# A four-layer graph network on one core: degrees, tile bounds and edge slots found by counting in sorted stretches instead of a histogram and shifts

## The chip, the cores and the metric

The kernel runs on one core of a Trainium2 chip. The metric is the device time of one execution in microseconds. Five engines work side by side, each through its own list of instructions, and meet at semaphores: PE (matrix products), DVE (vector operations), ACT (activations), POOL (here it issues the indirect loads) and SP (here it issues all other transfers). The profile shows one execution.

## What is computed

3125 nodes with 256 features, 50,000 edges (`src`, `dst`), sorted by target `dst`. Four layers, each `x = x + layer(relu(layernorm(x)))`. Cut to what matters here, the first half of layer 0 is

```
deg  = segment_sum(ones, dst) + 1            # self loops counted in
dinv = rsqrt(deg)
xw   = relu(layernorm(x)) @ W1
agg  = segment_sum(xw[src] * dinv[src] * dinv[dst], dst)
x1   = relu(agg + self loop + b1)
```

Then follow an attention layer with one head over the same edges (second half of layer 0), a gated edge convolution on 64 edge features, a message convolution and an attention layer with eight heads. All use the same edges and targets.

## The kernel before, in words

Nodes stand in 26 tiles (NT) of 128 (P). A tile's edges, contiguous since targets are sorted, are cut into **steps** of 128 slots; there are 416 steps (STEPS), each of one tile. Step tables are kept as 104 rows of 4 (ROWS, QS). In each layer POOL gathers one row of a table in memory for each of the 128 slots of a step (`gather_rounds`, L701: one indirect load for a step, 416 in a phase, with the step's column of `srcI` as row numbers), and PE adds them up by a product with a one-hot matrix of local targets (L1202), which DVE builds from `dloc` (L1725) and adds to `acc` (L1736). In the first phase the ring of gathered steps holds 16; from the 17th on, a gather waits for the scatter that frees its place.

The **prologue** has to make, ahead of the first gather: the degree of each node, the tile bounds, the step tables (tile and first edge of each step), the sources `srcI` and local targets `dloc` of each slot, and the table `table_gcn` with rows `xw * dinv`. It goes like this.

- SP loads targets and sources as 98 rows x 4 x 128 (L444 to L448), then X, the first weights `w_b` (L458), all other weights (L459 to L475) and two blocks of edge features (L481). It then waits for `steps_known`.
- DVE makes a code `dst * 4096 + src` of each edge; PE transposes the codes to columns of 128 edges (L1125), `E_col`. DVE splits the targets into tile and place in the tile.
- **Layernorm statistics** of X on DVE (L384 to L401).
- **Histogram** (`hist`): 28 rounds of twice 7 columns. For each column DVE builds a one-hot of the place (L1594, 128x128 bf16), for each seven one of the tile (L1596), PE multiplies them (L1134), and DVE adds the counts (L1604). PE's order has one round of it ahead of each tile of the **node products** `xw` (`node_products`: transposes L1145, products L1162), by the argument `meanwhile`. ACT normalises rows, copies the transposes and copies the products to `acc`.
- Degree, tile totals (PE L1171), bounds (L1617 to L1633) and the step tables (L1636 to L1646, `steps_known`) on DVE. SP stores the step tables and loads them back (L506 to L509).
- Scaling of `acc` by `dinv` on DVE (L1660, 26 operations); SP stores two tiles at a time to `table_gcn` (`store_rows`, L515).
- **Shifts**: a tile's edges begin anywhere in a column, so for each tile DVE builds two matrices (`shift_build`, L1651), PE moves all 391 columns by them (L1186), and DVE copies the result to the tile's first step (L1674). Six passes over 128 x 416 (L1682 to L1689) give `srcI`, `dloc` and the segment codes; L1692 gives `slots_ready`.
- POOL waits for all stores of `table_gcn` and for `slots_ready`, then gathers.
- Beside the first gathers: products of weights with attention vectors (L1700), and a round trip of the segment codes through memory (SP L523, L526, L528, L532) that finds the first slot of each target (L1717 to L1721); one-hots and PE's first scatter (L1202) come behind it.

The order on each engine is written out by hand; what stands ahead of a wait on an engine is done first, and nothing overtakes it.

Of the kernel before, what the change touches and what calls it, by code (L numbers as in the profile page):

```python
# [7 lines left out]
I32 = mybir.dt.int32  # L8
# [26 lines left out]
EW = EC + ECOLS + 1  # L35
HB = 7
HROUNDS = EC // (2 * HB)
# [50 lines left out]
def gnn_four_layers(nc, x, src, dst, edge_attr, g1_w, g1_b, g2_w, g2_as, g2_ad, g2_b,  # L88
# [13 lines left out]
    with ctx:  # L102
# [9 lines left out]

        step_table = dram("step_table", (2, STEPS), I32)
# [68 lines left out]

        E_col = Q[:, 0:EW]
        slots = Q[:, 800:800 + EC + STEPS]
        code_rows = Q[0:EQR, 1700:1700 + QS * P].rearrange("p (q e) -> p q e", q=QS)
        dst_f = Q[0:EQR, 2300:2300 + QS * P].rearrange("p (q e) -> p q e", q=QS)
        src_f = Q[0:EQR, 2900:2900 + QS * P].rearrange("p (q e) -> p q e", q=QS)
        lo_f = Q[:, 3500:3500 + EC]
        hi_f = Q[:, 3900:3900 + EC]
        tmp_a = Q[:, 4300:4300 + STEPS]  # L190
        tmp_b = Q[:, 4720:4720 + STEPS]
        seg_rows = Q[0:ROWS, 5140:5140 + QS * P].rearrange("p (q e) -> p q e", q=QS)
        prev_rows = Q[0:ROWS, 5660:5660 + QS * P].rearrange("p (q e) -> p q e", q=QS)
        dloc_out = Q[0:ROWS, 2300:2300 + QS * P // 2].bitcast(BF16).rearrange("p (q e) -> p q e", q=QS)
        next_rows = Q[0:ROWS, 2900:2900 + QS * P].rearrange("p (q e) -> p q e", q=QS)
        edge_pad = Q[0:1, 6176:6176 + P]
        step_i = Q[0:ROWS, 6304:6304 + QS].bitcast(I32)
        step_f = Q[0:ROWS, 6308:6308 + 4 * QS].rearrange("p (a q) -> p a q", a=4)
        step_out = Q[0:ROWS, 6324:6324 + 2 * QS].bitcast(I32).rearrange("p (a q) -> p a q", a=2)
        Hf = H[:, :, :].rearrange("p t c -> p (t c)")  # L200
        dst_i = Hf[0:EQR, 0:512].bitcast(I32).rearrange("p (q e) -> p q e", q=QS)
        src_i = Hf[0:EQR, 512:1024].bitcast(I32).rearrange("p (q e) -> p q e", q=QS)
        col_i = Hf[:, 1024:1024 + EC].bitcast(I32)
        col_j = Hf[:, 1420:1420 + EC].bitcast(I32)
        slot_i = Hf[:, 1820:1820 + STEPS].bitcast(I32)
        jB = Hf[:, 2240:2240 + STEPS].bitcast(I32)
        oh_lo = Hf[:, 2660:2660 + HB * P].bitcast(BF16).rearrange("p (b c n) -> p b c n", b=2, c=HB)
        oh_hi = Hf[:, 3556:3556 + HB * NT].bitcast(BF16).rearrange("p (b c n) -> p b c n", b=2, c=HB)
        indic = Hf[0:ROWS, 3740:3740 + 2 * QS * NT].rearrange("p (a q n) -> p a q n", a=2, q=QS)
        shift = Hf[:, 3948:3948 + 4 * P].rearrange("p (k a n) -> p k a n", k=2, a=2)  # L210
        diff = Hf[:, 4460:4460 + P]
        att_vec = Hf[:, 4588:4588 + 4 * D].rearrange("p (v d) -> p v d", v=4)
        att_tmp = Hf[:, 5612:5612 + D]
# [53 lines left out]
        codes_T = sem("codes_T")  # L267
        hist_oh = sem("hist_oh")
        hist_mm = sem("hist_mm")
        hist_add = sem("hist_add")  # L270
        counts = sem("counts")
        totals = sem("totals")
        deg_ready = sem("deg_ready")
        dinv_ready = sem("dinv_ready")
        tiles_known = sem("tiles_known")
# [3 lines left out]
        shift_ready = sem("shift_ready")  # L279
        shifted = sem("shifted")  # L280
        slots_copied = sem("slots_copied")
        slots_ready = sem("slots_ready")
        seg_ready = sem("seg_ready")
        seg_T = sem("seg_T")
# [155 lines left out]
        def _(sp):  # L440
            sp.wait_ge(pads_set, 4)
# [17 lines left out]
            sp.dma_start(w_c[:, :, 0:D], blocks(g2_w)).then_inc(prep("w_in"), 16)  # L459
# [17 lines left out]
            def rbf_load(m, b, space, reused):  # L477

                if reused:
# [19 lines left out]

            for b in range(2):  # L500
                rbf_load(0, b, early_space, False)

            sp.wait_ge(steps_known, 1)
            with nc.allow_non_contiguous_dma(reason="416 step entries"):
                for a in range(2):
# [1815 lines left out]
```

## Time and profile before

| What | us |
|---|---|
| runs: median (lowest to highest of 3) | 3337.71 (3337.32 to 3344.67) |
| the profiled execution's own time | 3339.99 |
| its span in the trace | 3337.9 |
| busy in the span: PE | 2454.6 (74%) |
| DVE | 2304.8 (69%) |
| POOL | 2139.5 (64%) |
| ACT | 1424.9 (43%) |

The span runs from the first instruction to the last in the trace; the own time is what the same execution took for the device. A timeline row gives the start in us, the duration, engine and line, the operation, the shape and, in brackets, the idle time of the engine before it and what ended that.

### The profile page before, as it was taken

How to read it: one execution, taken by the hardware profiler on the slowest of the kernel's cores; microseconds unless marked ns; L12 is line 12 of the kernel's file. 1: busy time of each engine (PE TensorE's matmuls, PEld its weight loads, DVE VectorE, ACT ScalarE, POOL GpSimd, SP SyncE). 2: the span in 40 equal slices, each digit the busy share in tenths (PEclk: the TensorE clock that was granted, in tenths of full speed). 3: DMA queues.
4: the chain of work that ended last, by engine and by line, in shares of the span. 5: the costliest groups of instructions: out<-in, count | busy, mean ns of one | idle time of the engine just before them, and what ended most of it. 6: DMA issues, size and time to landing. Idle time of an engine off the chain costs nothing. (4 is left out here: it accounts for less than half of the span.)

```text
span 3337.9 us, 56075 instructions
## 1 busy us (share of the span) xinstructions
PE 2454.6 (74%) x10702; PEld 1722.5 (52%) x10703; DVE 2304.8 (69%) x7150; ACT 1424.9 (43%) x2917; POOL 2139.5 (64%) x2233
## 2 busy tenths in 40 slices
PE   4679999983656566488888888888888737666771
PEld 3446666652434344366666677666666524444440
DVE  8766666653666667766666654777777638888888
ACT  2112222222333333666666545444444536555551
POOL 0067777737777774677777704777775367777764
PEclk9789999996777877699999999999999967778775
DMA  3145555544444444488888813444444034444441
GB/s 94 47 127 175 172 172 167 173 113 120 129 127 127 127 127 85 158 263 261 262 264 263 231 13 127 131 130 127 128 127 97 30 116 139 136 135 136 134 80 39
DMA packets 239478, 467.91 MB, mean 140 GB/s; under 512 B 50380, under 2 KB 150243, under 8 KB 239332
## 3 DMA queue, kind: packets, MB, share of 16 engines
q0 software_dynamic: 99840, 274.68, 30.4%
q1 hardware_dynamic: 139492, 191.79, 17.0%
q14 instruction: 116, 0.95, 0.1%
q8 instruction: 30, 0.49, 0.1%
HBM read 394.00 MB, written 72.28 MB: 140 GB/s over the span
## 5 line engine op out<-in xcount | busy, mean ns | idle before, releaser
L1736 DVE TENSOR_TENSOR acc<-acc,psum 128x256 f32 (+2 forms) x2080 | 875.1, 421 | 385.4 <-PE psum L1202 260.1
L1202 PE MATMUL psum<-G,onehot 128*128 128x256 f32 x2496 | 773.5, 405 | 147.1 <-DVE acc L1736 125.4
L1202 PEld LDWEIGHTS psum<-G,onehot 128*128 128x128 f32 x2496 | 429.1, 191 | 379.0 <-DVE acc L1736 282.3
L701 POOL DMA_INDIRECT G<-table_gcn,srcI x416 | 394.4, 948 | 306.6 <-DVEq L1692 176.7
L701 POOL DMA_INDIRECT G<-table_msg,srcI x416 | 395.7, 951 | 172.4 <-issue 87.1
L701 POOL DMA_INDIRECT G<-table_gate,srcI x416 | 407.1, 979 | 146.4 <-issue 90.9
L1499 PE MATMUL psum<-Q,H 128*128 x832 | 213.6, 403 | 32.6 <-ACT H L1049 32.4
L1069 ACT ACTIVATE G<-G 128x1024 f32<-128x1024 f32 x104 | 109.9, 1057 | 268.3 <-DVE G L2223 268.3
L896 ACT ACTIVATE HT<-HT 128x512 f32<-128x512 f32 x104 | 65.5, 630 | 367.2 <-DVE HT L1745 367.2
L1234 PE MATMUL psum<-w_gate,HT 128*128 128x256 f32 x832 | 219.3, 387 | 0.0
L1356 PE MATMUL psum<-G,onehot 128*128 128x258 f32 (+1 forms) x576 | 208.5, 504 | 5.5 <-DVE acc L1736 2.4
L1499 PEld LDWEIGHTS psum<-Q,H 128*128 128x128 f32 x832 | 164.6, 201 | 66.4 <-issue 43.3
L2159 DVE SCALAR_TENSOR_TENSOR G<-H,G 128x256 f32<-128x256 f32 x416 | 175.6, 423 | 33.0 <-issue 16.6
L1234 PE MATMUL psum<-w_gate,Q 128*128 128x256 f32 x736 | 190.0, 381 | 0.0
L2223 DVE TENSOR_TENSOR G<-G,psum 128x512 f32<-128x512 f32 x208 | 137.9, 683 | 59.1 <-PE psum L1499 53.7
L701 POOL DMA_INDIRECT G<-table_heads,srcI x144 | 137.7, 957 | 60.8 <-issue 29.8
L1234 PEld LDWEIGHTS psum<-w_gate,HT 128*128 128x128 f32 x832 | 155.9, 192 | 37.6 <-issue 18.3
L701 POOL DMA_INDIRECT HT<-table_gat,srcI x144 | 142.8, 992 | 43.9 <-issue 31.7
L701 POOL DMA_INDIRECT G<-table_gat,srcI x144 | 141.9, 985 | 44.1 <-issue 31.9
L701 POOL DMA_INDIRECT HT<-table_heads,srcI x144 | 139.0, 966 | 44.2 <-issue 33.8
L1745 DVE TENSOR_TENSOR Q<-psum,b_gate 128x512 f32<-128x512 f32 x92 | 63.6, 692 | 132.6 <-PE psum L1234 132.6
L701 POOL DMA_INDIRECT Q<-table_gat,srcI x128 | 128.8, 1006 | 39.0 <-issue 30.5
(321 smaller groups left out, 5122.8 us busy)
## 6 DMA issues: line engine op xcount, KB each, us to landing
H<-gate_rows SPq DMA_DIRECT2D x416, 128.0 KB
gate_rows<-HT SPq DMA_DIRECT2D x52, 512.0 KB, 3.4
HT<-dloc_rows SPq DMA_DIRECT2D x52, 512.0 KB
gate_rows<-Q SPq DMA_DIRECT2D x46, 512.0 KB, 3.5
H<-dloc_rows SPq DMA_DIRECT2D x26, 512.0 KB
HT<-in_edge_attr SPq DMA_DIRECT2D x52, 128.0 KB
G<-table_gcn,srcI POOLq DMA_INDIRECT x416
G<-table_gate,srcI POOLq DMA_INDIRECT x416
```

The costliest lines, as they stand in the source:

```text
L701: pool.indirect_dma_start(out=places[b][:, k, 0:width], out_offset=None, in_=table, in_offset=bass.IndirectOffsetOnAxis(ap=srcI[:, step:st ...
L896: nc.scalar.activation(space.gates[b][:, 2 * j:2 * j + 2, :], space.gates[b][:, 2 * j:2 * j + 2, :], ACT.Tanh, scale=0.5).then_inc(gate("g ...
L1069: nc.scalar.activation(G[:, 4 * q:4 * q + 4, 0:D], G[:, 4 * q:4 * q + 4, 0:D], ACT.Relu).then_inc(g3("relu"), 1)
L1202: nc.tensor.matmul(banks[4 + k % 2][:, 0:D], onehot[:, k, :], G[:, k, 0:D], start=True, stop=True).then_inc(ph("mm"), 1)
L1234: nc.tensor.matmul(place, space.hidden[b][:, h, k % 2, k // 2 * P:(k // 2 + 1) * P], w_gate[:, h, :], start=h == 0, stop=h == 1).then_inc( ...
L1356: nc.tensor.matmul(banks[sums[(ROUND * b + k) % len(sums)]][:, 0:D + w], onehot_b[(2 * b + k // GROUP) % RING][:, k % GROUP, :], G_b[b][:, ...
L1499: nc.tensor.matmul(banks[k // 2][:, (k % 2) * D:(k % 2 + 1) * D], onehotT_msg[:, 4 * q + k, :], Q[:, bass.ds(tile_of[4 * q + k] * D, D)], ...
L1736: nc.vector.tensor_tensor(acc[:, bass.ds(reg, 1), 0:width], acc[:, bass.ds(reg, 1), 0:width], banks[sums_in[k % len(sums_in)]][:, 0:width] ...
L1745: nc.vector.tensor_tensor(space.gates[b][:, 2 * j:2 * j + 2, :], banks[3].rearrange("p (k d) -> p k d", k=2), b_gate[:, :].unsqueeze(1).br ...
L2159: nc.vector.scalar_tensor_tensor(out=r, in0=gate_in[:, 4 * q + k, :], scalar=1.0, in1=r, op0=ALU.add, op1=ALU.mult).then_inc(gate("gated"), 1)
L2223: nc.vector.tensor_tensor(r, r, banks[k // 2].rearrange("p (k d) -> p k d", k=2), ALU.add).then_inc(g3("sum"), 1)
```

## The change

Nothing after the prologue is edited. Since targets are sorted, the number of edges whose target is below n is a position in the list, and it is found in two steps. Line numbers in this section are those of the changed kernel.

- **Places.** SP loads every 250th target first of all (200 words, L447); PE spreads them to all partitions (L1152). DVE counts for the start of each tile (L1578 to L1581) and for each node (`node_places`, four parts of 7, 6, 7 and 6 tiles, L1587 to L1591) how many of the 200 are below it, which names a stretch of 250 targets.
- **Rows.** POOL loads that stretch: one indirect load for the 26 tiles (L722), and one for each tile's 128 nodes (L727, 26 loads of 128 x 250).
- **Counts.** DVE counts in the tiles' stretches (L1602 to L1605, behind the statistics), PE spreads the result (L1182), and bounds and steps follow (L1622 to L1648) before the node products are done. Then `node_counts` does so for the nodes in two halves (L1616 to L1619). PE takes the difference of neighbouring nodes with two small products (L1186), which gives the degrees.
- **Slots.** The codes are stored to memory as one flat list (L490), and POOL loads 128 codes from each step's first edge with four indirect loads (L733). DVE splits them in rows (L1663 to L1670), PE transposes them to columns (L1189, L1192), DVE copies `srcI` and `dloc` (L1682, L1685).
- Gone: the transposed codes, the histogram, the totals, the shifts, the transposes of the segment codes back to rows, the load of the step table to all partitions (L509 of before). `node_products` has nothing between its tiles.
- On SP the other weights stand behind the wait for `steps_known` and the step tables.

```diff
 @block.sync
+            sp.dma_start(lasts_i[:, :], dst[0:E].rearrange("(o r e) -> o r e", o=1, e=LONG)[:, :, LONG - 1]).then_inc(lasts_in, 16)
             sp.wait_ge(pads_set, 4)
...
             sp.dma_start(w_b[:, :, :], blocks(g1_w)).then_inc(weights_in, 16)
+            sp.wait_ge(codes, 1)
+            sp.dma_start(codes_flat.rearrange("(q p e) -> p q e", p=EQR, e=P), code_i).then_inc(codes_stored, 16)
+            sp.wait_ge(steps_known, 1)
...
 @block.gpsimd
+            pool.wait_ge(places_ready, 1)
+            pool.indirect_dma_start(out=tile_rows_i, out_offset=None, in_=targets_flat,
+                                    in_offset=bass.IndirectOffsetOnAxis(ap=tile_at, axis=0)).then_inc(rows_in, 16)
+            for part, (lo, hi) in enumerate(PARTS):
+                pool.wait_ge(places_ready, part + 2)
+                for t in range(lo, hi):
+                    pool.indirect_dma_start(out=long_rows[t // HALF][:, t % HALF, :], out_offset=None, in_=targets_flat,
+                                            in_offset=bass.IndirectOffsetOnAxis(ap=long_i[:, t:t + 1], axis=0)
+                                            ).then_inc(node_rows_in[t // HALF], 16)
+            pool.wait_ge(codes_stored, 16)
+            pool.wait_ge(steps_known, 1)
+            for q in range(QS):
+                pool.indirect_dma_start(out=slot_codes[:, q, :], out_offset=None, in_=codes_flat.rearrange("(n o) -> n o", o=1),
+                                        in_offset=bass.IndirectOffsetOnAxis(ap=step_out[:, 1, q:q + 1], axis=0)
+                                        ).then_inc(rows_in, 16)
+            pool.wait_ge(spread_in, 4)
             pool.wait_ge(*n0.at("stored", 16 * PAIRS))
             pool.wait_ge(slots_ready, 1)
             gather_rounds(g0, table_gcn, D, 4, fours)
...
 @block.tensor
-            ahead = HROUNDS - NT
-            for it in range(ahead):
-                hist(it, it == 0)
-            node_products(n0, w_b, D, "h", ("row",), lambda t: hist(t + ahead, False))
...
-            rounds(pe, shift_pair, PAIRS)
+            pe.wait_ge(spread_in, 2)
+            nc.tensor.matmul(banks[1][:, 0:NT], tile_ones, ident[0:NT, 0:NT], start=True, stop=True).then_inc(spread, 1)
+            node_products(n0, w_b, D, "h", ("row",))
+            pe.wait_ge(spread_in, 4)
+            for a in range(2):
+                nc.tensor.matmul(banks[0][:, 0:NT], up[:, a, :], before[:, a:a + NT], start=a == 0, stop=a == 1).then_inc(spread, 1)
...
 @block.vector
+            def node_places(part, lo, hi):
+                n = hi - lo
+                some = less[:, 0:n * LONGS].rearrange("p (t r) -> p t r", t=n)
+                seq.done(nc.vector.tensor_tensor(some, banks[0][:, 0:LONGS].unsqueeze(1).broadcast_to([P, n, LONGS]),
+                                                 node_id[:, lo:hi].unsqueeze(2).broadcast_to([P, n, LONGS]), ALU.is_lt))
+                seq.done(nc.vector.reduce_sum(long_f[:, lo:hi], some, X_AXIS))
...
+            node_counts(0)
+            node_counts(1)
+            dve.wait_ge(spread_in, 4)
+            dve.wait_ge(spread, 4)
+            seq.done(nc.vector.tensor_tensor(tb[:, CNT, :], banks[0][:, 0:NT], before[:, 0:NT], ALU.subtract))
...
             dve.wait_ge(dinv_ready, 1)
```

How the order moves, at three places (Q, G, H, HT and acc are large buffers in SBUF, psum stands for the accumulators; a row is an operation, out<-in, with its shape). First **PE from its first product on**. Before, transposes of the codes (L1125) and histogram products (L1134) stand around the transposes (L1145) and products (L1162) of the nodes:

```order
L1125 MATMUL psum<-ident,Q 128x98 x4
L1134 MATMUL psum<-H 128x26 x28
L1145 MATMUL psum<-ident,pair_space 128x128 x2
L1134 MATMUL psum<-H 128x26 x14
L1145 MATMUL psum<-ident,pair_space 128x128 x2
L1162 MATMUL psum<-w_b,pair_space 128x256 x2
L1134 MATMUL psum<-H 128x26 x14
```

In the changed kernel the spreading of the targets (L1152) and of the tile counts (L1182) stands ahead, and the node products (transposes L1162, products L1177) follow one another:

```order
L1152 MATMUL psum<-H,ones 128x200
L1182 MATMUL psum<-ident,H 128x26
L1162 MATMUL psum<-ident,pair_space 128x128 x4
L1177 MATMUL psum<-w_b,pair_space 128x256 x2
L1162 MATMUL psum<-ident,pair_space 128x128 x2
L1177 MATMUL psum<-w_b,pair_space 128x256 x2
```

The histogram has left the row of products, and two small products stand ahead of it. PE's end of the node products in the changed kernel, with the neighbours' difference (L1186) and the transposes of slots behind them:

```order
L1162 MATMUL psum<-ident,pair_space 128x128 x2
L1177 MATMUL psum<-w_b,pair_space 128x256 x4
L1186 MATMUL psum<-Q,H 128x26 x2
L1189 MATMUL psum<-ident,HT 128x104 x4
L1192 MATMUL psum<-ident,Q 128x104 x4
L1195 MATMUL psum<-ident,Q 128x104 x4
L1211 MATMUL psum<-ident,HT 128x128 x2
```

These stand behind the last node product, so the degrees come after all of them.

Second, **DVE from the last step operation on**. Before (scaling L1660, matrices of a shift L1651, copy of shifted codes L1674):

```order
L1646 TENSOR_SCALAR Q<-Q 104x4
L1657 UNCONDITIONAL_BRANCH
L1657 ISA
L1660 REGISTER_ALU
L1660 TENSOR_SCALAR acc<-acc,dinv 128x256
L1660 ISA
L1660 TENSOR_SCALAR acc<-acc,dinv 128x256
L1657 REGISTER_ALU
L1657 COMPARE_AND_BRANCH
L1651 TENSOR_SCALAR H<-H,tb 128x128 x4
L1666 TENSOR_LOAD tile_i
L1674 ISA
```

In the changed kernel the counts of the nodes (L1616 to L1619) come next, then the degree (L1655):

```order
L1648 TENSOR_SCALAR Q<-Q 104x4
L1616 TENSOR_TENSOR H<-Q 128x1750
L1618 TENSOR_REDUCE Q<-H 128x7
L1616 TENSOR_TENSOR H<-Q 128x1500
L1618 TENSOR_REDUCE Q<-H 128x6
L1619 TENSOR_TENSOR Q<-Q 128x13
L1616 TENSOR_TENSOR H<-G,Q 128x1750
L1618 TENSOR_REDUCE Q<-H 128x7
L1616 TENSOR_TENSOR H<-G,Q 128x1500
L1618 TENSOR_REDUCE Q<-H 128x6
L1619 TENSOR_TENSOR Q<-Q 128x13
L1655 TENSOR_TENSOR tb<-psum,Q 128x26
```

and, behind eleven operations on the slots, the last of which stands first here, the scaling (L1679) and the copies of the slots:

```order
L1670 TENSOR_SCALAR Q<-HT,Q 104x128 x4
L1676 UNCONDITIONAL_BRANCH
L1676 ISA
L1679 REGISTER_ALU
L1679 TENSOR_SCALAR acc<-acc,dinv 128x256
L1679 ISA
L1679 TENSOR_SCALAR acc<-acc,dinv 128x256
L1676 REGISTER_ALU
L1676 COMPARE_AND_BRANCH
L1682 CAST srcI<-psum 128x416
L1685 COPY dloc<-psum 128x416
```

The scaling, which stood right behind the steps, now stands behind the counts and the slots; the shifts behind it are gone.

Third, **POOL ahead of its gathers**. Before:

```order
L680 IOTA iota_col 128x1
L682 IOTA H 128x128
L684 IOTA Q 104x4
L701 DMA G<-table_gcn,srcI 128x256 x416
L715 MEMSET acc 128x7072
```

In the changed kernel (rows of the targets L722 and L727, codes of the slots L733, gathers L712):

```order
L693 IOTA H 128x128
L695 IOTA Q 104x4
L722 DMA H<-in_dst,Q 26x250
L727 DMA Q<-in_dst,Q 128x250 x13
L727 DMA G<-in_dst,Q 128x250 x13
L733 DMA Q<-codes_flat,Q 104x128 x4
L712 DMA G<-table_gcn,srcI 128x256 x416
```

31 indirect loads have been put ahead of the 416 gathers.

## Rows read from the trace of the kernel before

**Rows 1.** Waits of 0 to 310 us: us in total, times, longest.
```profile
POOL G L701 <- DVEq L1692: 176.7, 1, 176.7
```

**Rows 2.** POOL's timeline: the 1st, 17th and last gather of the GCN phase.
```profile
180.42 1.13 POOL L701 DMA_INDIRECT G<-table_gcn,srcI  x1 [176.72 <-DVEq L1692]
...
203.21 0.94 POOL L701 DMA_INDIRECT G<-table_gcn,srcI  x1 [2.87 <-PE psum L1202]
...
703.76 0.94 POOL L701 DMA_INDIRECT G<-table_gcn,srcI  x1 [0.30 <-issue]
```

**Rows 3.** DVE's timeline, 0 to 180 us.
```profile
18.15 9.75 DVE L384 BATCH_NORM_STATS2 stats<-X  x26 [6.64 <-DMA X<-in_x]
...
29.67 0.19 DVE L401 SCALAR_TENSOR_TENSOR nmr<-mean,rstd 128x26 f32<-128x26 f32 x1
...
125.29 0.17 DVE L1646 TENSOR_SCALAR Q<-Q 104x4 int32<-104x4 f32 x1
125.68 8.76 DVE L1660 TENSOR_SCALAR acc<-acc,dinv  x26 [0.22 <-issue]
...
178.71 0.59 DVE L1689 SCALAR_TENSOR_TENSOR Q<-Q 128x416 f32<-128x416 f32 x1
```

**Rows 4.** Groups of DVE by line and form, 0 to 202 us: busy us, mean ns.
```profile
L1594 DVE TENSOR_SCALAR H<-iota_bf,Q 128x128 bf16<-128x128 bf16 x392 | 68.6, 248 | 3.3 <-PE psum L1134 3.3
...
L1713 DVE TENSOR_SCALAR Q<-Q 104x128 bf16<-104x128 f32 x4 | 0.9, 294 | 0.0
...
L1718 DVE TENSOR_SCALAR Q<-Q 104x512 f32<-104x512 f32 x1 | 0.4, 426 | 0.0
```

**Rows 5.** Timeline of SP's queue of issues, 0 to 200 us.
```profile
11.49 0.71 SPq L459 DMA_DIRECT2D w_c<-in_L_gnn_W  x1
...
27.57 2.28 SPq L481 DMA_DIRECT2D HT<-in_edge_attr  x2
...
125.49 0.83 SPq L506 DMA_DIRECT2D step_table<-Q  x2
133.95 0.23 SPq L508 DMA_DIRECT2D step_row<-step_table  x1
...
135.00 11.90 SPq L515 DMA_DIRECT2D table_gcn<-acc  x13
...
187.95 0.35 SPq L523 DMA_DIRECT2D slot_rows<-Q  x1
```

**Rows 6.** DMA issues: KB each, median us from issue to landing.
```profile
table_gcn<-acc SPq DMA_DIRECT2D x13, 256.0 KB, 2.5
...
b_upd<-in_L_gnn_b_upd SPq DMA_DIRECT2D x1, 128.0 KB, 6.3
```

**Rows 7.** Groups of DVE by line and form, whole span.
```profile
L1968 DVE TENSOR_TENSOR G<-G,psum 128x1024 f32<-128x1024 f32 x36 | 43.0, 1195 | 0.0
...
L1909 DVE TENSOR_REDUCE HT<-psum 128x256 f32<-128x768 f32 x26 | 24.7, 949 | 0.0
```

**Rows 8.** PE's timeline: first scatter, and the second set of products.
```profile
201.71 1.22 PE L1202 MATMUL psum<-G,onehot 128*128 128x256 f32 x2
...
725.59 0.64 PE L1145 MATMUL psum<-ident,pair_space 128*128 128x128 f32 x2
...
727.70 0.38 PE L1145 MATMUL psum<-ident,pair_space 128*128 128x128 f32 x2
...
757.12 1.91 PE L1162 MATMUL psum<-w_c,pair_space 128*128 128x258 f32 x8
```

**Rows 9.** PE's timeline, products beside the histogram.
```profile
39.39 1.92 PE L1162 MATMUL psum<-w_b,pair_space 128*128 128x256 f32 x4
...
106.06 1.03 PE L1162 MATMUL psum<-w_b,pair_space 128*128 128x256 f32 x4
```

**Rows 10.** Timeline of POOL and DVE, 785 to 786 us.
```profile
785.57 1.78 POOL L701 DMA_INDIRECT HT<-table_gat,srcI  x1 [0.30 <-issue]
785.81 0.72 DVE L1859 TENSOR_SCALAR HT<-HT,iota_col 128x2048 bf16<-128x2048 bf16 x1
```

More of the change, by code:

```diff
@@ L1120, in _ @@
         def _(pe):
-            pe.wait_ge(consts, 10)
-            pe.wait_ge(codes, 1)
-            for q in range(QS):
-                nc.tensor.transpose(banks[0][:, q * P:q * P + EQR], code_rows[:, q, :], ident[0:EQR, 0:EQR]).then_inc(codes_T, 1)
-            def hist(it, first_round):
-                for b in range(2):
-                    if not first_round:
-                        pe.wait_ge(hist_add, 2 * it + b - 1)
-                    pe.wait_ge(hist_oh, (2 * it + b + 1) * (HB + 1))
-                    for c in range(HB):
-                        nc.tensor.matmul(banks[1 - b][:, 0:NT], oh_lo[:, b, c, :], oh_hi[:, b, c, :],
-                                         start=c == 0, stop=c == HB - 1).then_inc(hist_mm, 1)
+            pe.wait_ge(consts, 12)
+            pe.wait_ge(spread_in, 1)
+            nc.tensor.matmul(banks[0][:, 0:LONGS], ones[0:1, :], lasts_f[:, :], start=True, stop=True).then_inc(spread, 1)
             pe.wait_ge(weights_in, 16)
@@ L1571, in _ @@
-            nc.vector.scalar_tensor_tensor(out=code_rows, in0=dst_f, scalar=float(CODE), in1=src_f,
+            nc.vector.scalar_tensor_tensor(out=code_i, in0=dst_i, scalar=float(CODE), in1=src_i,
                                            op0=ALU.mult, op1=ALU.add).then_inc(codes, 1)
-            dve.wait_ge(codes_T, QS)
-            for q in range(QS):
-                seq.done(nc.vector.tensor_copy(E_col[:, q * EQR:(q + 1) * EQR], banks[0][:, q * P:q * P + EQR]))
-            seq.done(nc.vector.tensor_copy(col_i[:, :], E_col[:, 0:EC]))
@@ new lines, in _, with node_counts @@
+            nc.vector.tensor_scalar(tile_ones, ones[0:NT, :], tile_f[:, 0:1], None, ALU.mult).then_inc(spread_in, 1)
+            def node_counts(half):
+                t = slice(HALF * half, HALF * half + HALF)
+                dve.wait_ge(node_rows_in[half], 16 * HALF)
+                for u in (7, HALF):
+                    v = slice(7 * (u > 7), u)
+                    n = v.stop - v.start
+                    some = less[:, 0:n * LONG].rearrange("p (t e) -> p t e", t=n)
+                    mine = slice(HALF * half + v.start, HALF * half + u)
+                    seq.done(nc.vector.tensor_tensor(some, long_rows[half][:, v, :],
+                                                     node_id[:, mine].unsqueeze(2).broadcast_to([P, n, LONG]), ALU.is_lt))
+                    seq.done(nc.vector.reduce_sum(found[:, mine], some, X_AXIS))
+                nc.vector.tensor_tensor(before[:, t], long_f[:, t], found[:, t], ALU.add).then_inc(spread_in, 1)
@@ new lines, in _ @@
+            seq.start(nc.vector.memset(first[:, 0:1], 0.0))
+            dve.wait_ge(rows_in, 16 + 16 * QS)
+            seq.start(nc.vector.tensor_scalar(slot_src, slot_codes, CODE - 1, None, ALU.bitwise_and))
+            seq.done(nc.vector.tensor_scalar(slot_dst, slot_codes, 12, None, ALU.logical_shift_right))
+            nc.vector.tensor_copy(src_f, slot_src).then_inc(spread_in, 1)
+            for q in range(QS):
+                nc.vector.tensor_scalar(dloc_f[:, q, :], slot_dst[:, q, :], step_f[:, 5, q:q + 1], None, ALU.add).then_inc(dloc_ready, 1)
+                nc.vector.tensor_scalar(dloc_out[:, q, :], slot_dst[:, q, :], step_f[:, 5, q:q + 1], None, ALU.add).then_inc(dloc_ready, 1)
@@ L1655, in _ @@
+            for q in range(QS):
+                nc.vector.tensor_scalar(seg_rows[:, q, :], slot_dst[:, q, :], step_f[:, 4, q:q + 1], None,
+                                        ALU.add).then_inc(seg_rows_ready, 1)
             dve.wait_ge(dinv_ready, 1)
@@ L1661, in _ @@
                                             None, ALU.mult).then_inc(n0("out"), 1)
[L1662 to L1691 removed]
+            dve.wait_ge(slots_T, QS)
+            seq.done(nc.vector.tensor_copy(srcI[:, :], banks[6][:, 0:STEPS]))
             dve.sem_inc(slots_ready, 1)
[L1693 removed]
+            dve.wait_ge(slots_T, 2 * QS)
+            seq.done(nc.vector.tensor_copy(dloc[:, :], banks[7][:, 0:STEPS]))
+            dve.wait_ge(steps_in, 16)
             dve.wait_ge(prep("w_in"), 16 * 6)
```

289 lines of the change are left out of this document (115 added, 174 removed).

## The prediction

> **What bounds the kernel now.** The page's busy table names no engine: PE has 74% of the span, DVE 69%, POOL 64%. So I read the place that the change touches, the stretch before the first gather, and ask who ends it. The waits of the first 310 us have one entry that dwarfs the rest: POOL's first gather waited 176.7 us, for DVE's queue at L1692, where `slots_ready` is given [rows 1]. POOL then runs free: from the 17th gather at 203.21 to the 416th at 703.76 are 399 steps of 1.2545 us, and the rows read 0.95 busy plus 0.30 "issue" [rows 2]. The GCN phase is therefore as long as 416 gathers, and each microsecond by which the first one comes earlier should come off the end, until something else gates it. The first gather stands at 180.42.
>
> The way to it is one chain of DVE and PE: layernorm statistics from 18.15 (X has landed) to 29.86, histogram with the products beside it, tile and step tables until 125.46, scaling by dinv from 125.68 for 8.76 us, then 26 shifts and the passes until 179.3 [rows 3]. In the histogram DVE is the busy one: 392 one-hots at 248 ns, whose idle time before them is 3.3 us in all [rows 4]; PE's products (L1145, L1162) are spread thin among them.
>
> **What the change removes.** From the statistics' end to the steps, 95.6 us become something else; the 26 shifts behind the scaling (from 134.4 on) go altogether, and the passes behind them shrink to two copies. What it adds must now be laid out as a new chain. New waits stand in it: PE for the tile rows, with the products behind; POOL for the places, with the gathers behind; SP for the codes and the steps, with the weights and the row stores behind.
>
> **DVE up to the products.** The 200 targets are loaded first on SP. Their landing has no row of its own: a lower bound is the 2.5 us of a plain store, an upper one the 7.6 us from the issue of two tables of 416 single words (125.49) to their use (133.95, less the 0.83 of the issues) [rows 5, 6]. I take it as landed at 6, cast, spread by one matmul, so that the place counting starts about 8.0, and 1.2 later the tile places are known. Each of four parts compares 1400 or 1200 elements and sums them. By 1195 ns for 1024 elements with a PSUM operand and 949 ns for a reduce of 768 [rows 7], 5200 elements cost 5200 x (1.167 + 1.236) = 12.5 us, plus eight small operations of 0.2: 14.1. Parts end at 13.0, 16.2, 20.0 and 23.3. The statistics, which could have started at 18.15, start there, 5.2 late, and take the same 11.7: 35.0. Four small operations on the tile rows, a matmul: 37.
>
> **PE.** Nothing runs beside the products any more. The same loop stands later in the kernel (L1162 into `w_c`): one tile took 2.11 us at the lower clock (725.59 to 727.70), then 24 tiles 31.3 us (727.70 to 759.03, 1.305 each) [rows 8]. Two slow tiles, 24 fast ones and the first transposes: 36.5 us, so 37.0 + 36.5 = 73.5. Which level holds is the first uncertain cost. Four product matmuls took 1.92 us at 39.39 and 1.03 at 106.06 [rows 9], so both occurred before; at 2.11 for all 26, the 1.2 GHz level throughout, the stretch would be 55 us, 18.4 more. I take the nearer row, the same loop without a histogram.
>
> **POOL, beside it.** One load of 26 rows and 26 of 128 rows x 250 words stand ahead of the gathers. The forms in the order listing are those of a gather (one offset for each partition, a run of words), so I price them at 1.25 [rows 2]. They start when part 1 is ready at 13.0 and, POOL being slower than DVE's parts, end at 13.0 + 26 x 1.25 = 45.5; landing after 2.5 to 6.3 us (the latter a load of 128 small pieces) [rows 6]: 48 to 52. The four slot loads wait for the steps (41.5, below): 50.5, landed by 57.
>
> **DVE under the products.** Bounds and steps are 21 operations, as before mostly 0.17 to 0.27 long: 4.5 us, so 41.5 instead of 125.46. The counts are two halves of 3250 elements, 3250 x 2.403 + 0.2 = 8.0 each: 49.5, then 57.5 (60 if the second half's rows land at 52). PE needs them at 73.5, so this side has 14 to 16 us of slack. Without it, every microsecond of the row loads would be on the path.
>
> **SP.** Some 21 weight loads now stand behind the wait for the steps and behind the step tables, about 50; they took 18.4 us of issue (11.49 to 29.85) [rows 5], so SP is free at about 68, with two edge loads in that. The first row store needs it at 80. The slack is 12 us: nothing on the path. `w_c` and `w_heads` are needed on DVE at 89.5 and have landed by about 60.
>
> **After the products, on the path.** The count matmuls and three operations for the degree: 1.7, 75.2. Slots: three operations of 104 x 512 at 0.43 and twelve of 104 x 128 at 0.23 to 0.29 [rows 4], 4.4: 79.6. DVE's scaling loop stands behind them in program order, so they are on the path although the loop doesn't need them. The loop, 8.76: 88.4. Its stores follow it pair by pair; thirteen took 11.90 when all was ready [rows 5], so they bound: 80.4 + 11.9 = 92.3, landed 2.5 later [rows 6]: 94.8. The copy of `srcI` is done at 89. First gather at **94.9** instead of 180.42: 85.5 us earlier.
>
> **What is late next.** PE's first scatter came at 201.71 [rows 8], 21.3 behind the first gather, so the ring of 16 was full and the 17th gather waited 2.87 [rows 2]. It hangs on the segment round trip, whose first store SP issued at 187.95 [rows 5]. Now that store comes right behind the row stores, at 92.7; 13.8 later PE scatters, at 106.5, 11.6 behind the first gather. So the ring's stall should go: 2.6 at the 17th, a little at those behind. With 415 steps of 1.2545 the last gather stands at 94.9 + 520.6 = 615.5 instead of 703.76: **88.3 us earlier** (85.5 if the stall returns). Scatters move up by 95, so PE isn't what ends the phase. The later phases are not edited and move along.
>
> The profiled execution took 3339.99, and 3339.99 - 88.3 = 3251.7. It stands 2.3 above the median of the runs, so the forecast is **3249**. 0.3%, 10 us, is about what a measurement of this kernel can tell from no change.
>
> **Rivals.**
> Forecast as above, chance 0.72. Its own range: -6 (targets at 2.5, somewhat cheaper compares) to +13 (targets at 7.6 and late by as much again, some slow tiles, the stall at the ring): 3243 to 3262.
>
> The products stay at the lower clock: +18.4, 3267; chance 0.11. For it: PE is nearly idle between 1 and 37 us, and the first two tiles at L1162 were slow after a wait as well. Against it: these then rose within three tiles [rows 8], and the slow rows before had a histogram among them. The Trainium skill, page "TensorE: Matmul & The Clock Gate", section "What's actually happening", puts it so: the default state is throttled, and activity releases it; the rows at 106.06 and 727.70 agree that a denser stretch is granted 2.4 GHz.
>
> The row loads come late: chance 0.09. They are issued while DVE works, and where POOL's descriptor writing met a DVE operation it grew: 1.78 instead of 0.95 beside a TENSOR_SCALAR of 128 x 2048 bf16 [rows 10]. If all 26 grew by 0.83, they would end 21.6 later, at 67, the second counts at 78 instead of 57.5, the path 4 to 5 later: 3254. If each took twice 1.25, the last would end at 78, and the path would be 15 to 18 later: 3265. The Trainium skill, page "SBUF — State Buffer", section "Who interferes with whom", says that VectorE in a 2-port mode and GpSimd lock each other out of a shared port pair for a whole instruction; the row at 785.57 agrees.
>
> Slower: the loads of words are cut word by word. The source is a list of single words, each row load covers 32,000 of them, and a gather handles 128 pieces in 0.95 us, 7.4 ns each. Then a load costs 237 us on POOL, 26 of them 6.2 ms, and the kernel stands near 9.4 ms. It decides from about 5.3 us for a load: (88 + 16) / 26 + 1.25. Against it stands that the listing shows 128 x 250 in the form of 128 x 256. Chance 0.03.
>
> The gathers start earlier and the phase ends as before, because something else in it, an edge block on PE or a transfer, keeps its old time: 3338; chance 0.03. Something ends the phase that moves less, or other phases lose by the new layout (up to 40 us lost): 3255 to 3290; chance 0.02.
>
> **Chances and range.** Faster by over 0.3%: 0.72 + 0.11 + 0.09 + 0.02 = 0.94. Same 0.03, slower 0.03. The range takes the forecast's own and reaches to the lower clock and the late loads, with one of the two added to the forecast's upper side: 3238 to 3278.
>
> **What would show it.** First gather at 92 to 100; 1.25 for each row load on POOL, done by 50; DVE's statistics start near 23; steps known near 42; PE's products between 37 and 75 and mostly at 1.03 per four; an idle DVE between about 58 and 74; the 17th gather with a wait of 0.3. Wrong, if the first gather moves and the last one doesn't by as much, if a load of rows lasts over 5 us, or if DVE's counts end behind the products.

## The result, and the profile after

Measured 3255.24 us (median of 4 runs, 3253.77 to 3258.26) against 3338.34 before (3337.32 to 3344.67): ratio 0.9748, 95% interval 0.9731 to 0.9765. Forecast was 3249, a ratio of 0.9734 to the median it was made from. The profiled execution took 3254.81 and spans 3252.8 us, 85.1 less than before.

The waits of the first 220 us of the changed kernel (us in total, times, longest), which answer to [rows 1]:

```profile
POOL G L712 <- DMA table_gcn<-acc: 39.6, 1, 39.6
...
DVE tb L1655 <- PE psum L1186: 15.4, 1, 15.4
...
POOL G L712 <- PE psum L1201: 8.5, 28, 0.3
```

POOL's wait is 39.6 us instead of 176.7 and is ended by the landing of the table's rows; DVE waits 15.4 us for the product that makes the degrees. POOL's timeline, which answers to [rows 2]:

```profile
11.45 0.97 POOL L727 DMA_INDIRECT Q<-in_dst,Q  x1 [2.46 <-DVE Q L1591]
...
39.03 2.83 POOL L727 DMA_INDIRECT G<-in_dst,Q  x1 [0.30 <-issue]
...
43.41 2.21 POOL L727 DMA_INDIRECT G<-in_dst,Q  x1 [0.30 <-issue]
45.93 0.95 POOL L727 DMA_INDIRECT G<-in_dst,Q  x1 [0.30 <-issue]
...
51.06 2.23 POOL L733 DMA_INDIRECT Q<-codes_flat,Q  x1 [0.30 <-issue]
92.91 0.96 POOL L712 DMA_INDIRECT G<-table_gcn,srcI  x1 [39.62 <-DMA table_gcn<-acc]
...
113.08 0.94 POOL L712 DMA_INDIRECT G<-table_gcn,srcI  x1 [0.30 <-PE psum L1201]
...
612.76 0.94 POOL L712 DMA_INDIRECT G<-table_gcn,srcI  x1 [0.30 <-PE psum L1201]
```

First gather 92.91 (forecast 94.9), last one 612.76 (615.5). The 17th, at 113.08, waits 0.30: the ring's stall is gone. The row loads cost 0.94 to 0.98 + 0.30 each like a gather, from 11.45 to 46.88, but for two of them and one slot load (51.06), to which the experiments come back. DVE's timeline [rows 3]:

```profile
3.61 0.25 DVE L1568 CAST H<-H 1x200 f32<-1x200 int32 x1 [3.49 <-DMA H<-in_dst]
...
7.51 1.59 DVE L1587 TENSOR_TENSOR H<-psum,Q 128x1400 f32<-128x1400 f32 x1
...
21.26 9.77 DVE L389 BATCH_NORM_STATS2 stats<-X  x26
...
38.99 0.16 DVE L1648 TENSOR_SCALAR Q<-Q 104x4 int32<-104x4 f32 x1
39.06 1.98 DVE L1616 TENSOR_TENSOR H<-Q 128x1750 f32<-128x1750 int32 x1
...
43.08 1.72 DVE L1616 TENSOR_TENSOR H<-Q 128x1500 f32<-128x1500 int32 x1
...
50.45 1.98 DVE L1616 TENSOR_TENSOR H<-G,Q 128x1750 f32<-128x1750 int32 x1 [3.69 <-DMA G<-in_dst,Q]
...
57.99 0.17 DVE L1619 TENSOR_TENSOR Q<-Q 128x13 f32<-128x13 f32 x1
73.59 0.18 DVE L1655 TENSOR_TENSOR tb<-psum,Q 128x26 f32<-128x26 f32 x1 [15.43 <-PE psum L1186]
...
77.78 6.91 DVE L1679 TENSOR_SCALAR acc<-acc,dinv  x26
```

Statistics start at 21.26, steps are known at 39.15 instead of 125.46, counts end at 58.16, and then DVE idles until PE has the degrees at 73.59. PE's timeline [rows 8, 9]:

```profile
35.98 2.07 PE L1177 MATMUL psum<-w_b,pair_space 128*128 128x256 f32 x4
...
38.22 1.03 PE L1177 MATMUL psum<-w_b,pair_space 128*128 128x256 f32 x4
...
40.82 0.44 PE L1162 MATMUL psum<-ident,pair_space 128*128 128x128 f32 x2 [0.16 <-ACT pair_space L803]
...
71.23 1.89 PE L1177 MATMUL psum<-w_b,pair_space 128*128 128x256 f32 x8
...
105.34 1.22 PE L1201 MATMUL psum<-G,onehot 128*128 128x256 f32 x2
```

Four product matmuls took 2.07 once, 1.03 from the second tile on: the 2.4 GHz level. The granted clock was 1.00 from 38 to 73 us; in the kernel before, whose products stand beside the histogram, it was 0.77 over 56 to 125 us. (For the slow first tile the profile reads 1.00 as well, since its record of the clock only begins behind it; the level of that tile is taken from its duration.) But every second tile waits 0.16 to 0.17 for ACT's row, and 26 tiles took 38.3 us, not 36.5. SP's queue [rows 5]:

```profile
39.18 0.82 SPq L494 DMA_DIRECT2D step_table<-Q  x2
48.01 0.22 SPq L496 DMA_DIRECT2D step_row<-step_table  x1
...
78.60 11.72 SPq L522 DMA_DIRECT2D table_gcn<-acc  x13
...
90.97 0.46 SPq L530 DMA_DIRECT2D slot_rows<-Q  x1
```

The stores run behind the scaling and bound, as forecast; the round trip's first store is at 90.97 and PE scatters at 105.34.

**Where it came out differently: behind the gathers.** The last GCN gather came 91.0 us earlier, the end of the span 85.1. The first gather of the last layer (before 2686.89, after 2594.68) was still 92.2 earlier; in this pair of traces, what was given back lies in the last layer. One stretch from that gather to the end, before and after (us, busy time of PE, PEld, DVE, ACT, POOL, then granted clock, DMA share, GB/s):

```profile
2686.90:3337.90 651.00, 377.21 (x1456) 237.64 (x1456) 513.23 (x1344) 331.18 (x654) 461.58 (x494) 0.73 0.42 116
```

```profile
2594.70:3252.80 658.10, 392.09 (x1456) 247.22 (x1456) 513.98 (x1344) 331.03 (x654) 461.17 (x494) 0.70 0.42 114
```

Same instructions, 7.1 us longer, PE busy for 15 us more at a granted clock of 0.70 against 0.73. No line of this layer was edited.

### The profile page after: what moved, and what is told of

Read it like the earlier page. It is cut to its first block and busy times, and to the rows that moved or that the text cites. A ratio compares the mean times of both kernels' runs of the same rounds, so it can differ in the third digit from the quotient of the medians.

```text
span 3252.8 us, 53675 instructions
## 1 busy us (share of the span) xinstructions
PE 2406.0 (74%) x10212; PEld 1689.4 (52%) x10213; DVE 2220.7 (68%) x6595; ACT 1425.8 (44%) x2917; POOL 2174.3 (67%) x2266
## 5 line engine op out<-in xcount | busy, mean ns | idle before, releaser
L712 POOL DMA_INDIRECT G<-table_msg,srcI x416 | 395.7, 951 | 172.0 <-issue 88.6
L712 POOL DMA_INDIRECT G<-table_gcn,srcI x416 | 394.4, 948 | 166.0 <-issue 102.0
L712 POOL DMA_INDIRECT G<-table_gate,srcI x416 | 407.2, 979 | 146.4 <-issue 90.1
L2145 DVE SCALAR_TENSOR_TENSOR G<-H,G 128x256 f32<-128x256 f32 x416 | 175.8, 423 | 32.6 <-issue 16.8
L712 POOL DMA_INDIRECT G<-table_heads,srcI x144 | 138.5, 962 | 64.7 <-issue 28.9
L712 POOL DMA_INDIRECT HT<-table_gat,srcI x144 | 143.3, 995 | 43.9 <-issue 32.0
L712 POOL DMA_INDIRECT G<-table_gat,srcI x144 | 142.9, 992 | 44.0 <-issue 31.5
L712 POOL DMA_INDIRECT HT<-table_heads,srcI x144 | 139.0, 965 | 45.5 <-issue 31.1
L712 POOL DMA_INDIRECT Q<-table_gat,srcI x128 | 128.5, 1004 | 39.0 <-issue 28.9
```

The costliest lines, as they stand in the source:

```text
L712: pool.indirect_dma_start(out=places[b][:, k, 0:width], out_offset=None, in_=table, in_offset=bass.IndirectOffsetOnAxis(ap=srcI[:, step:st ...
L2145: nc.vector.scalar_tensor_tensor(out=r, in0=gate_in[:, 4 * q + k, :], scalar=1.0, in1=r, op0=ALU.add, op1=ALU.mult).then_inc(gate("gated"), 1)
```

## Experiments

**1. The same two kernels again.** Is the longer last layer the program's or the execution's?

> The changed kernel once more. In its first trace the last GCN gather came 91.0 us earlier than before, the span ended only 85.1 earlier; 7.1 of that is a longer last phase (first gather of table_heads to the end: 658.1 against 651.0) in which the granted clock was 0.70 against 0.73. Theory A, chance of the execution: the first gather stands at 92.9 again (within 1), and the last phase comes out between 648 and 660, unlike the first time. Theory B, the program itself: the last phase takes 658 again within 1.5.

> The kernel before once more, for a second sample of its last phase. Theory A: anywhere between 645 and 660. Theory B: 651 within 1.5, at a granted clock of 0.73.

Measured: first gather 93.97, last layer 655.7 (clock 0.73); before 178.90 and 651.7 (0.74). Timed, the ratio was 0.9755 (0.973 to 0.9779). The first gather stands 1.06 later than in the first trace, just outside theory A's 1: here two tiles, not one, ran at the lower level (2.07 and 1.91 for four matmuls), and the products ended 1.05 later.

The 658 of theory B did not come back, but its 651 for the kernel before did; theory A's ranges hold both. In this pair, too, the end moved less than the last GCN gather: 80.0 against 87.6. A part of the loss stood elsewhere: the stretch from the last gather of the message layer to the first of the last layer took 121.7 instead of 118.8.

All fourteen traces of this study, of twelve kernels, have the same later layers. In them, first gather to end is 3151.6 to 3173.8. The last layer takes 647.8 to 655.7 where its clock was 0.73 or 0.74, 653.2 to 658.1 at 0.72, and 658.1 and 659.2 at 0.70; in one trace (experiment 2) the stretch ahead of it took 129.3 at a clock of 0.84, where the kernel before had 118.8 at 0.94. One kernel alone (the first version of experiment 7) took 3240.41 to 3260.78 in four executions. So the loss lies within what executions of one kernel differ by, as theory A has it, and the longer stretches had the lower granted clock. Why it was lower was not sought. Only two of the traces are of the kernel before (3157.5 and 3160.3, mean 3158.9), and the eleven with the whole change have a mean of 3163.3, so a share of a few us that belongs to the change can't be excluded.

**2. The slots' operations ahead of the wait for the degrees.**

```diff
             node_counts(0)
             node_counts(1)
-            dve.wait_ge(spread_in, 4)
-            dve.wait_ge(spread, 4)
-            seq.done(nc.vector.tensor_tensor(tb[:, CNT, :], banks[0][:, 0:NT], before[:, 0:NT], ALU.subtract))
...
             dve.wait_ge(rows_in, 16 + 16 * QS)
             seq.start(nc.vector.tensor_scalar(slot_src, slot_codes, CODE - 1, None, ALU.bitwise_and))
...
+            dve.wait_ge(spread_in, 4)
+            dve.wait_ge(spread, 4)
+            seq.done(nc.vector.tensor_tensor(tb[:, CNT, :], banks[0][:, 0:NT], before[:, 0:NT], ALU.subtract))
```

> DVE's slot operations stand ahead of the wait for the counts' product, in the 15.4 us in which DVE is idle. If the chain products, degree, slots, scaling, stores is the path (theory), first gather 3.4 us earlier, 89.5. If the stores or the gathers wait for something else (rival), 92.9 as in the changed kernel.

First gather 91.01, against 92.91 and 93.97 in two traces of the changed kernel: 1.9 to 3.0, less than the 3.4. The rows of the stores show how: they started at 76.69 (78.60 and 79.66 in the others) and took 11.72 as there. The path is the forecast one. Two things took from the 3.4: the products ended 0.9 later than in the first trace, and the scaling now waits 0.56 for ACT's root, so that it starts 2.8 sooner behind the products, not 3.4. The time, 3259.68 (ratio 0.9732, 0.9707 to 0.9757), can't be told from the changed kernel's.

**3. One part alone: the slots changed, the histogram kept.**

```diff
+            pool.wait_ge(codes_stored, 16)
+            pool.wait_ge(steps_known, 1)
+            for q in range(QS):
+                pool.indirect_dma_start(out=slot_codes[:, q, :], out_offset=None, in_=codes_flat.rearrange("(n o) -> n o", o=1),
...
-            rounds(pe, shift_pair, PAIRS)
...
-            rounds(dve, shift_pair, PAIRS)
...
+            dve.wait_ge(slots_T, QS)
+            seq.done(nc.vector.tensor_copy(srcI[:, :], banks[6][:, 0:STEPS]))
```

> The kernel before with the slots alone changed: four indirect loads from the flat codes in place of the 26 shifts, the histogram kept. Steps stay at 125.5 and the scaling ends at 134.4; slots' loads end near 131 and land by 134; slots and transposes end near 140; the row stores (135 to 147) and their landing then bound, first gather near 149.5, 30 earlier than before. So 30 of the first gather's 86 to 87 would be the shifts', 56 to 57 the histogram's. Rival: the histogram is cheaper to lose than that, because the slots' loads wait behind something in the old order: first gather later than 155.

POOL's timeline of it:

```profile
149.96 0.97 POOL L710 DMA_INDIRECT G<-table_gcn,srcI  x1 [18.49 <-DMA table_gcn<-acc]
```

First gather at 149.96, 30.5 earlier than in the first trace of before, released by the stores. Ratio 0.9919 (0.9902 to 0.9936), some 27 us. So of the 85 to 88 us by which the first gather moved, the shifts gave some 30; the other 56 to 57 are the rest of the change, with the histogram as its main part.

**4. Row loads in halves.** Twice as many instructions for the same words, for the last 13 loads and for all 26.

```diff
-                    pool.indirect_dma_start(out=long_rows[t // HALF][:, t % HALF, :], out_offset=None, in_=targets_flat,
-                                            in_offset=bass.IndirectOffsetOnAxis(ap=long_i[:, t:t + 1], axis=0)
+                    for a, b in zip(cuts, cuts[1:]):
+                        at = (long_j if a else long_i)[:, t:t + 1]
+                        pool.indirect_dma_start(out=long_rows[t // HALF][:, t % HALF, a:b], out_offset=None, in_=targets_flat,
+                                                in_offset=bass.IndirectOffsetOnAxis(ap=at, axis=0)
```

(`cuts` is 0, 125, 250 for the loads that are halved; `long_j` is the place plus 125.)

> The last 13 loads of target rows are made as 26 of 125 words each, same bytes. Theory (POOL's price is by the load, 1.25 us, and the counts have 15 us of slack): POOL's row loads end near 63 instead of 47, the second counts near 74.5, first gather 93 to 95.5, practically unmoved. Rival (the price goes by words, or the transfers set it): loads end near 47 as before.

> All 26 loads of target rows are made as 52 of 125 words. Theory: row loads end near 79, the second counts near 89 to 91, behind the products (73.5); first gather 108 to 111, 15 to 17 later than in the changed kernel, and the last GCN gather as much later. Rival (price by words): no move.

With all in halves, the first gather stood at 109.96, in the range of 108 to 111, and the last GCN gather 17.1 later than in the changed kernel: the price goes by the load, and once its slack is used up it is on the path. With 13 in halves the first gather stood at 100.85, not 93 to 95.5. POOL's side of the theory held (the last row load began at 61.73 and ended at 62.68, near the 63 expected); the transfer's side didn't. Each of the two kernels has one execution, so their times are not compared. Last row load on POOL and the DVE comparison that needs it, first with 13 in halves, then with all:

```profile
61.73 0.95 POOL L731 DMA_INDIRECT G<-in_dst,Q  x1 [0.30 <-issue]
...
72.63 1.98 DVE L1621 TENSOR_TENSOR H<-G,Q 128x1750 f32<-128x1750 int32 x1 [25.03 <-DMA G<-in_dst,Q]
```

```profile
78.05 0.94 POOL L731 DMA_INDIRECT G<-in_dst,Q  x1 [0.30 <-issue]
...
81.72 1.98 DVE L1621 TENSOR_TENSOR H<-G,Q 128x1750 f32<-128x1750 int32 x1 [22.81 <-DMA G<-in_dst,Q]
```

The halved rows were used 10.9 us after the last load started where 13 loads are halved, 3.7 after where all are. SP issued its weights and edge loads from 50.5 to 72.6 in the first of the two and was done with them at 69.6 in the second, before its last row load at 78. So a new theory: row loads queue behind the weights' transfers.

**5. The weights first.** The weights and edge loads back ahead of the wait for the steps, in the changed kernel and in the one with 13 halves.

```diff
-            sp.wait_ge(steps_known, 1)
...
             for b in range(2):
                 rbf_load(0, b, early_space, False)
+            sp.wait_ge(steps_known, 1)
```

> The changed kernel with SP's weights and edge loads back ahead of the wait for the steps, as before. Theory (row loads wait for transfers of weights issued beside them): the second half's rows are there within 3.7 us of the last load's start at 46 and the counts end by 58; but 15 us of slack hide it, so the first gather stays at 92.5 to 94.0. Rival: the early weights hold up X or the first row loads, the statistics start after 22 or the row loads land later than 51, first gather 95 or later.

> The 13 loads in halves, with the weights first. The halved loads alone had the last row load issued at 61.7 and used at 72.6, 10.9 later, and the first gather at 100.9. Theory (the weights issued at 51 to 66 were in its way): use within 4 of the issue at 61.7, so at 65.7, counts end at 73.3, first gather 93 to 95. Rival (many small row pieces queue behind one another): lag of 8 or more again, first gather near 100.

With 13 halves and the weights first, POOL and DVE:

```profile
61.83 0.94 POOL L732 DMA_INDIRECT G<-in_dst,Q  x1 [0.30 <-issue]
...
65.56 1.98 DVE L1622 TENSOR_TENSOR H<-G,Q 128x1750 f32<-128x1750 int32 x1 [17.89 <-DMA G<-in_dst,Q]
```

3.7 instead of 10.9 for the same loads at the same time, and the first gather at 94.02: the weights were in the way. In the changed kernel itself the move did nothing to the first gather (93.25) or the time (ratio 0.977, 0.9747 to 0.9792), as expected. But its rows were used 5.1 after the last load's start, not 3.7 or less. In seven traces with 26 whole loads this lag is 4.4 to 10.6.

What else stands in the way at 46 to 52 us wasn't separated, but the traces point at the stores of the step tables, single words that SP issues at 39. What the DMA engines moved in the first trace of the changed kernel (last number, GB/s) in two stretches:

```profile
42.00:47.00 5.00, 4.48 (x22) 3.00 (x22) 4.66 (x4) 4.31 (x11) 4.11 (x3) 1.00 0.63 31
48.00:50.00 2.00, 1.83 (x10) 1.36 (x11) 0.00 (x0) 1.72 (x5) 1.39 (x3) 1.00 0.73 208
```

SP's load of the stored tables waits for these stores and came at 48.01. In all seven traces the rows were used only behind that load, 1.9 to 5.0 us after its issue. No run moves the stores, so that they hold up the rows is not shown.

**6. Counts only after all loads.**

```diff
+            dve.wait_ge(node_rows_in[1], 16 * HALF)
+            dve.wait_ge(rows_in, 16 + 16 * QS)
             node_counts(0)
```

> DVE starts the first counts only when all rows and slot codes have landed. In the changed kernel two of the row loads took 2.83 and 2.21 and one slot load 2.23 on POOL instead of 0.95 to 0.99, each beside a comparison of two operands in SBUF (128 x 1750 or 1500). Theory (those comparisons hold up POOL's writing of the load): every load takes 0.94 to 1.0, the slot loads end at 49, counts start near 52 and end near 68, before the products, first gather unmoved at 92.5 to 94. Rival (POOL's own hiccup): long loads at the same places in the list.

All row and slot loads took 0.94 to 1.00, and the last row load and the last slot load were issued 3.1 us earlier than in the changed kernel:

```profile
39.05 0.95 POOL L727 DMA_INDIRECT G<-in_dst,Q  x1 [0.31 <-issue]
...
42.81 0.94 POOL L727 DMA_INDIRECT G<-in_dst,Q  x1 [0.30 <-issue]
...
47.93 0.98 POOL L733 DMA_INDIRECT Q<-codes_flat,Q  x1 [0.30 <-issue]
...
53.26 1.98 DVE L1616 TENSOR_TENSOR H<-Q 128x1750 f32<-128x1750 int32 x1 [14.09 <-issue]
...
68.41 0.17 DVE L1619 TENSOR_TENSOR Q<-Q 128x13 f32<-128x13 f32 x1
```

Counts ended at 68.6, ahead of the products, and the first gather stood at 93.17. So DVE's comparisons held the loads up. In the changed kernel each of the three long loads ended 0.8 to 0.9 behind the comparison that ran beside it (41.86 and 41.04, 45.62 and 44.80, 53.29 and 52.43): as if most of its 0.95 ran only then. The loads beside the comparisons of `node_places` weren't held up:

```profile
17.74 0.95 POOL L727 DMA_INDIRECT Q<-in_dst,Q  x1 [0.30 <-issue]
18.99 0.95 POOL L727 DMA_INDIRECT Q<-in_dst,Q  x1 [0.30 <-issue]
...
17.86 1.39 DVE L1587 TENSOR_TENSOR H<-psum,Q 128x1200 f32<-128x1200 f32 x1
```

Those have one operand in PSUM, and both in f32; the counts' have both in SBUF, one in int32. No experiment separates the two, but the last layer in the first trace of the changed kernel does. There gathers meet L1923, with two f32 operands in SBUF, and L1954, with two f32 operands of which one is in PSUM:

```profile
3017.57 0.56 DVE L1923 SCALAR_TENSOR_TENSOR Q<-Q 128x392 f32<-128x392 f32 x1
3017.63 1.31 POOL L712 DMA_INDIRECT Q<-table_heads,srcI  x1 [0.30 <-issue]
...
2728.90 1.18 DVE L1954 TENSOR_TENSOR HT<-HT,psum 128x1024 f32<-128x1024 f32 x1
2728.91 0.95 POOL L712 DMA_INDIRECT G<-table_heads,srcI  x1 [0.30 <-issue]
```

All 13 gathers that began beside an L1923 ended 0.82 to 0.83 after it and took up to 1.31; the 88 that began beside an L1954, twice as long, took 0.94 to 0.95. So two operands in SBUF hold up a load without an int32. The order of the starts counts as well: L2145 (two f32 operands in SBUF, 0.42 us) held up the 87 gathers that began 0.04 to 0.28 after its start, and not the 54 that began from 0.07 ahead of it to 0.02 after. The load at 39.03 began 0.03 ahead of its comparison and was held up all the same; why is open.

**7. Scaling beside the products.** The degrees' product after 14 of 26 tiles, ACT's root after 18, DVE scales tiles as they come. The second version has the product after 16 and the slots ahead of it, the third also the weights first.

```diff
-            product_rows(n0, ACT.Copy, D, True, to=acc)
...
+            product_rows(n0, ACT.Copy, D, True, to=acc, between=roots, at=9)
...
-            node_products(n0, w_b, D, "h", ("row",))
...
+            def degrees():
+                pe.wait_ge(spread_in, 4)
+                for a in range(2):
+                    nc.tensor.matmul(banks[0][:, 0:NT], up[:, a, :], before[:, a:a + NT], start=a == 0, stop=a == 1).then_inc(spread, 1)
+            node_products(n0, w_b, D, "h", ("row",), degrees, 8)
...
-            dve.wait_ge(*n0.at("row", NT))
-            with dve.Fori(0, PAIRS) as it:
...
+                with dve.Fori(low, high) as it:
+                    dve.wait_ge(*n0.at("row", 2 * it + 2))
```

(Of the second version; the first has 7 for the 8, pairs of tiles, and scales 12 tiles ahead of the slots and 14 behind them.)

> The counts' product stands after the 14th of the 26 tiles, the root after the 18th, and DVE scales tiles as they come, with SP's stores behind it. If the degrees held up the scaling only because they stood behind all products (theory): stores end near 76, first gather near 78 instead of 92.9, end 15 earlier; the first scatter then follows the first gather by 12 to 13 as in the changed kernel. Rival: the early counts stall PE or ACT (rows of the second half late), first gather 85 or later. Rival: the end moves by less than the first gather, since the phase is bound by something other than the gathers.

> Counts' product after 16 tiles, so that PE needn't wait for DVE, slots ahead of it in DVE's idle time, root after 18, one scaling loop. Row stores from 65 to 77 without a gap, first gather near 79.5, against 82.2 with the slots in the middle of the scaling and 92.9 to 94.0 in the changed kernel. The end moves as far as the first gather, within the scatter of the later phases (first gather to end: 3156 to 3168 in six traces). Rival: the last tiles, which PE finishes at 75, are stored by 78.5 and the gain stops at 81.

> The second version of the scaling beside the products (counts' product after 16 tiles, slots ahead of it) with the weights first. In the second version the rows landed 8.4 after the last load's start, PE waited 2.0 for the counts, the root stood at 67.0, the row stores ran from 68.4 to 80.1, first gather 82.7. Theory: rows land by 50.5, no wait of PE, root at 63 to 64, stores from 64.5 to 77, first gather near 79.5, end 13 to 14 earlier than the changed kernel's. Rival: the last tile's product, at 76, bounds and nothing is gained over 82.

First gathers: 82.21, 82.71, 80.03, where 78, 79.5 and 79.5 were expected. The first version lost 1.3 on PE waiting for the counts, waited until 64.7 for the root, and put the slots into the middle of the scaling, so that 13 stores took 13.5 us. The second had its rows 10.6 after the last load's start (8.4 after its end), PE waited 2.0, stores began at 68.39. In the third PE did not wait for the counts, though the rows came at 52.4 and not by 50.5; SP and POOL:

```profile
65.68 11.77 SPq L534 DMA_DIRECT2D table_gcn<-acc  x13
...
80.03 1.20 POOL L724 DMA_INDIRECT G<-table_gcn,srcI  x1 [28.01 <-DMA table_gcn<-acc]
```

Ratios 0.9717 (0.9687 to 0.9747), 0.971 (0.9696 to 0.9724) and 0.9708 (0.9686 to 0.9729). The first gather is 10 to 14 us ahead of the changed kernel's. Timed together with the third, the changed kernel with the weights first had 0.977 (0.9747 to 0.9792), and the second's interval lies below the changed kernel's first one: these two are ahead of the changed kernel, by 0.4 and 0.6%. The first version's interval just overlaps that of the changed kernel timed with it (0.973 to 0.9779), and the three can't be told apart from each other.

## Why the prediction came out as it did, by its steps

- **The first gather bounds, and the rest moves with it.** Right for the GCN phase: first gather 87.5 earlier (85.5 forecast), last one 91.0 (88.3), the ring's stall gone. The step "the later phases are not edited and move along" is the one that missed: 5.9 of the 91.0 were not there at the end, 7.6 of 87.6 in the repeat. No such difference can be read from one pair of traces, with 20 us between executions of one kernel (experiment 1). That the time came within 6.2 of 3249 has two opposite misses in it: the GCN phase ended 2.7 earlier than forecast, and the later phases gave back more.
- **The sum to the first gather.** It is 2.0 off, in part by luck: the products began 2.2 earlier (34.8 for 37.0) and took 1.8 more, degree and slots took 1.4 less, the stores 0.2 less.
- **Targets.** Used at 3.61, not 6: the price lay near the lower end of 2.5 to 7.6. It made the prologue 2 earlier.
- **Places and counts.** 13.7 for 14.1 and 7.7 twice for 8.0 twice: the two rows of [rows 7] scale with the number of elements.
- **Products.** 38.3 for 36.5, although one tile and not two was slow. The term was mis-sized by the loop that it was taken from: there DVE normalises the rows and ACT does one operation on each tile, here ACT does three, PE waits for its row at every second tile, and a pair of tiles takes 2.87 instead of 2.61 (read from the rows; no run moves these operations). Slots took 3.5 for 4.4. The scaling, 6.9 for 8.8, gained nothing, since the stores behind it bound (11.72).
- **Lower clock throughout.** It didn't happen: one tile at 2.07, the rest at 1.03, behind a PE that had been idle from 5.0 to 34.3. By the Trainium skill, page "TensorE: Matmul & The Clock Gate", section "What's actually happening", activity releases the throttle; these rows agree. The "denser stretch" of the prediction is not plain in its row at 106.06: there the granted clock rose from 0.50 (100 to 103 us) to 1.00 (103 to 106) with 21 matmuls on PE in either.
- **Row loads late.** Hidden here, as forecast, with DVE idle for 15.4 (14 to 16 forecast). But the landing of 2.5 to 6.3 was too short for the worst case: 3.4 to 8.4 from the last load's end to use in the traces of whole loads, 10 with weights beside halved ones. The mechanism of POOL and DVE was right, its form was too narrow: [rows 10] has a TENSOR_SCALAR in bf16, while here operations with both operands in SBUF did it (2.83 and 2.21 instead of 0.95). Both leave the same mark: the load ends 0.82 after the operation, in [rows 10] at 787.35 against 786.53. The Trainium skill, page "SBUF — State Buffer", section "Who interferes with whom", lets an operation with two SBUF inputs collide with a GpSimd (POOL) instruction that reads SBUF; the 2.83 and 2.21 agree. The same section of the Trainium skill tells of a probe in which tensor_tensor did not hold up a transfer's issue; here one did, and the measurement decides.
- **Loads cut word by word.** Excluded: 0.95 for 128 rows of 250 words, as of 256.
- **SP's weights.** Not on the path, as forecast (moved back: 93.25). That they delay other transfers was not forecast.

## What to carry to other kernels

Follow the one wait ahead of a long, steady phase: there, a microsecond in the prologue is a microsecond of the phase. Where engines are given new work beside others, the slack should be worked out with the transfers' landing under load, not with a quiet median, and loads that nobody needs yet shouldn't be issued beside those somebody waits for (7 us of the first gather with 13 loads in halves, nothing in the changed kernel, whose slack hides it). A product that is needed early should stand early on its engine; it was worth another 10 to 14 us of the prologue here.

## What the runs showed of the hardware

An indirect load of 128 pieces costs POOL 0.95 + 0.30 us whether the pieces are 125, 250 or 256 words; fewer pieces were not cheaper (104 of 128 words 0.98, 26 of 250 words 1.10). A comparison of two SBUF operands on DVE (f32 with int32, 1.72 to 1.98 us) stretched a load begun beside it to 2.21 to 2.83, and an operation on two f32 operands in SBUF (0.56 us) one to 1.31: the load ended 0.82 to 0.86 after the operation. One of two f32 operands, one of them in PSUM, did not (0.94 to 0.95 beside 1.18 us). The granted clock of the last layer was 0.70 to 0.74 over fourteen traces, and the layer 648 to 659 us long.
